# A long-convolution and top-8 mixing kernel: SyncE's order, the place of the filter rows' split, and phases on ScalarE

### What is the reference?

```python
# filter of each channel h, from 64 damped rotating modes n
dtA = A * dt[:, None]                                # A = -exp(log_A_real) + 1j * A_imag
Ct = Cc * (exp(dtA) - 1) / A
K = 2 * einsum('hn,hnl->hl', Ct, exp(dtA[:, :, None] * arange(L))).real
# causal convolution of every channel with its filter, skip, mask by length
y = irfft(rfft(x, n=2*L) * rfft(K, n=2*L)[None], n=2*L)[..., :L] + x * D[:, None]
y = y * (arange(L)[None, :] < length[:, None])[:, None, :]
# router over each row of 1024, top 8 of 64 experts
flat = y.reshape(B * H, L)
scores = softmax(einsum('th,eh->te', flat, router_weight) + router_bias)
w = scores where among the top 8, else 0
out = x + flat * w.sum(-1, keepdims=True) + einsum('te,eh->th', w, expert_bias)
```

### What does the change do?

SyncE: in each group it now writes the filter row first, then stores, then loads the tiles, then sends the next input. VectorE: the low part of the filter row of group g+2 is formed near the end of group g instead of near the start of group g+1, and the tables are made ahead of the first mix instead of behind the second scale. GpSimd: the sums of pairs come first in a group; the three products and the sum for phases and decay are gone from the loop, and one copy of the rates of the next eight channels to a fixed place (`rates_now`) stands in for them. ScalarE: forms the phases channel by channel with a scale per channel (16 activations and two with an offset), takes Exp directly of scaled steps (8 activations instead of one), and rounds pairs ahead of both.

```diff
@@ -131,15 +131,15 @@
         qx = sb("qx", [P, 6, H])
         cb_hi = sb("cb_hi", [P, H], F32R)
         ci = sb("ci", [P, 2, H], I32)
-        turn_hi = sb("turn_hi", [P, H])
-        turn_lo = sb("turn_lo", [P, H])
-        decay = sb("decay", [P, H])
+
+        rates = sb("rates", [P, 3, H])
+        turn_hi, turn_lo, decay = (rates[:, i, :] for i in range(3))
+        rates_now = sb("rates_now", [P, 3, HB])
         coef_own = sb("coef_own", [P, H])
         coef_oth = sb("coef_oth", [P, H])
         ph = sb("ph", [P, HB, NJ])
         ph_int = sb("ph_int", [P, HB, NJ])
         ph_lo = sb("ph_lo", [P, HB, NJ])
-        dec = sb("dec", [P, HB, NI + NA])
         sn = sb("sn", [P, HB, NJ])
         ex = sb("ex", [P, HB, NI + NA])
         w_own = sb("w_own", [P, HB, NA])
@@ -194,7 +194,7 @@
         head_dve = [sem(f"head_dve{i}") for i in range(2)]
         head_act = [sem(f"head_act{i}") for i in range(2)]
         decay_ready = sem("decay_ready")
-        dec_made = sem("dec_made")
+        rates_placed = sem("rates_placed")
         ex_ready = sem("ex_ready")
         tab_pool = sem("tab_pool")
         tab_dve = sem("tab_dve")
@@ -298,20 +298,21 @@
             sp.dma_start(toe_g[0][:, :, :].bitcast(F32), toeplitz[1]).then_inc(g_loaded[0], 16)
 
             def group(g, it, k):
+                if there(g + 1):
+                    write_filter(g + 1)
+                if there(g - 3):
+
+                    sp.wait_ge(final, 2 * g - 4)
+                    sp.dma_start(out[g - 3], zs[(k - 3) % 4][:, :, :, :].rearrange("p c j b -> p (c j b)"))\
+                      .then_inc(out_stored[(k - 3) % 4], 16)
+                if there(g + 1):
+                    load_tiles(g + 1, k + 1)
                 if there(g + 2):
 
                     sp.wait_ge(u_lo_ready, g + 1)
                     if paired(g):
                         sp.wait_ge(s_ready, g)
                     sp.dma_start(us[k % 2][:, :, :, :], x_rev[g + 2]).then_inc(u_loaded[k % 2], 16)
-                if there(g + 1):
-                    write_filter(g + 1)
-                    load_tiles(g + 1, k + 1)
-                if there(g - 3):
-
-                    sp.wait_ge(final, 2 * g - 4)
-                    sp.dma_start(out[g - 3], zs[(k - 3) % 4][:, :, :, :].rearrange("p c j b -> p (c j b)"))\
-                      .then_inc(out_stored[(k - 3) % 4], 16)
                 if there(g - 1):
                     sp.dma_start(xs[(k - 1) % 2][:, :, :, :], x[g - 1]).then_inc(x_loaded[(k - 1) % 2], 16)
 
@@ -334,30 +335,28 @@
             nc.gpsimd.memset(dsk[:, :], 0.0).then_inc(zeros_made, 1)
             nc.gpsimd.memset(tab_w[:, :, :], 0.0).then_inc(zeros_made, 1)
 
-            def phases(nb, c0=0, c1=HB, done=tab_pool):
+            def first_phases(c0, c1, done):
 
                 n = c1 - c0
-                hs = slice(c0, c1) if isinstance(nb, int) and nb == 0 else bass.ts(nb, HB)
-                if not (isinstance(nb, int) and nb == 0):
-
-                    pool.wait_ge(tab_dve, STEPS * nb)
-
-                def along_steps(a, width=NJ):
-                    return a[:, hs].unsqueeze(2).broadcast_to([P, n, width])
-
-                def for_channels(a, width=NJ):
-                    return a[:, 0:width].unsqueeze(1).broadcast_to([P, n, width])
+
+                def along_steps(a):
+                    return a[:, c0:c1].unsqueeze(2).broadcast_to([P, n, NJ])
+
+                def for_channels(a):
+                    return a[:, 0:NJ].unsqueeze(1).broadcast_to([P, n, NJ])
 
                 nc.gpsimd.tensor_tensor(ph[:, c0:c1, :], along_steps(turn_hi), for_channels(st), ALU.mult)\
                   .then_inc(done, 1)
                 nc.gpsimd.tensor_tensor(ph_lo[:, c0:c1, :], along_steps(turn_lo), for_channels(st), ALU.mult)\
                   .then_inc(done, 1)
-                pool.wait_ge(done, 3 * nb + 1)
+                pool.wait_ge(done, 1)
                 nc.gpsimd.tensor_tensor(ph[:, c0:c1, :], ph[:, c0:c1, :], for_channels(off), ALU.add)\
                   .then_inc(done, 1)
-                if not (isinstance(nb, int) and nb == 0):
-                    nc.gpsimd.tensor_tensor(dec[:, c0:c1, :], along_steps(decay, NI + NA), for_channels(st, NI + NA),
-                                            ALU.mult).then_inc(dec_made, 1)
+
+            def place_rates(nb):
+
+                pool.wait_ge(ex_ready, nb)
+                nc.gpsimd.tensor_copy(rates_now[:, :, :], rates[:, :, bass.ts(nb, HB)]).then_inc(rates_placed, 1)
 
             def residual(g, it, k, half):
 
@@ -412,23 +411,17 @@
             pool.wait_ge(steps_loaded, 32)
 
             pool.wait_ge(head_dve[0], 10)
-            phases(0, 2, 4, head_pool)
+            first_phases(2, 4, head_pool)
             pool.wait_ge(head_dve[1], 5)
-            phases(0, 4, HB)
+            first_phases(4, HB, tab_pool)
 
             def group(g, it, k):
+                if paired(g + 1):
+                    add_pairs(g + 1, it + (k + 1) // UNROLL, (k + 1) % UNROLL)
                 if k == 0 and there(g + UNROLL):
-
-                    pool.wait_ge(u_lo_ready, g + 2)
-                    phases(it + 1)
-                if k == 2 and there(g + UNROLL - k):
-
-                    pool.wait_ge(tab_dve, STEPS * it + 2 * STEPS)
+                    place_rates(it + 1)
                 if there(g - 2):
                     residual(g - 2, it, k - 2, 0)
-                if paired(g + 1):
-                    add_pairs(g + 1, it + (k + 1) // UNROLL, (k + 1) % UNROLL)
-                if there(g - 2):
                     residual(g - 2, it, k - 2, 1)
 
             run(pool, group, G - 1)
@@ -488,10 +481,26 @@
                 act.wait_ge(done, STEPS * nb + 5)
                 nc.scalar.activation(sn[:, c0:c1, :], ph[:, c0:c1, :], ACT.Sin, scale=TWO_PI).then_inc(made, 1)
 
+            def phases(nb):
+
+                act.wait_ge(rates_placed, nb)
+                act.wait_ge(tab_dve, STEPS * nb)
+                for part, o in ((0, ph), (1, ph_lo)):
+                    for c in range(HB):
+                        ins = nc.scalar.activation(o[:, c, :], st[:, :], ACT.Copy, scale=rates_now[:, part, c:c + 1])
+                    ins.then_inc(tab_pool, 1)
+                act.wait_ge(tab_pool, 3 * nb + 1)
+
+                nc.scalar.activation(ph[:, :, 0:NI + NA], ph[:, :, 0:NI + NA], ACT.Identity, bias=off[:, 0:1])
+                nc.scalar.activation(ph[:, :, NI + NA:NJ], ph[:, :, NI + NA:NJ], ACT.Identity, bias=off[:, NJ - 1:NJ])\
+                  .then_inc(tab_pool, 1)
+
             def tables(nb):
 
-                act.wait_ge(dec_made, nb)
-                nc.scalar.activation(ex[:, :, :], dec[:, :, :], ACT.Exp).then_inc(ex_ready, 1)
+                act.wait_ge(tab_dve, STEPS * nb)
+                for c in range(HB):
+                    ins = nc.scalar.activation(ex[:, c, :], st[:, 0:NI + NA], ACT.Exp, scale=rates_now[:, 2, c:c + 1])
+                ins.then_inc(ex_ready, 1)
                 sines(nb)
 
             def round_filter(g):
@@ -545,10 +554,12 @@
                     copy_middle(g)
                 if there(g - 1):
                     scale_weights(g - 1)
+                if paired(g + 1):
+                    split_pairs(g + 1)
+                if k == 0 and there(g + UNROLL):
+                    phases(it + 1)
                 if k == 1 and there(g + UNROLL - k):
                     tables(it + 1)
-                if paired(g + 1):
-                    split_pairs(g + 1)
                 if there(g + 2):
                     round_filter(g + 2)
                 if there(g - 1) and there(g + 1):
...
@@ -951,8 +962,6 @@
                     split_pairs(g)
                 masked(g, it, k, 0, 0)
                 if there(g + 1):
-                    if not (isinstance(g, int) and g == 0):
-                        split_filter(g + 1)
                     split(g + 1, k + 1)
                 if isinstance(g, int) and g == 0:
                     dve.wait_ge(expert_hi_ready, 1)
@@ -967,11 +976,11 @@
                     scale(g - 2, k - 2, 0)
                 if there(g - 1):
                     weigh(g - 1)
+                if tables_next and k == 2:
+                    make_tables(it + 1, 0, HB, *steady)
                 if there(g - 2):
                     mix(g - 2, k - 2, 0)
                     scale(g - 2, k - 2, 1)
-                if tables_next and k == 2:
-                    make_tables(it + 1, 0, HB, *steady)
                 masked(g, it, k, 0, 1)
                 if there(g - 2):
                     mix(g - 2, k - 2, 1)
@@ -985,6 +994,8 @@
                     reduce_phases(it + 1, 0, HB, *steady, steps=(0, 1))
                 if there(g - 1):
                     low_weights(g - 1)
+                if there(g + 2):
+                    split_filter(g + 2)
                 if paired(g):
                     masked_evens(g, k)
                 else:
```

(14 more changed lines are left out.)

### What did one profiled run look like?

The page is one execution under the profiler, slowest core; times in us unless marked ns, Lnnn a source line. Parts: engine busy times, 40 slices in busy tenths (PEclk is TensorE's granted clock), DMA queues, the critical chain, the costliest instruction groups (busy, mean ns, idle before and its releaser), DMA issues.

```text
span 633.2 us, 11099 instructions
## 1 busy us (share of the span) xinstructions
PE 574.0 (91%) x3675; PEld 487.0 (77%) x3675; DVE 487.8 (77%) x940; ACT 208.4 (33%) x426; POOL 239.3 (38%) x148
## 2 busy tenths in 40 slices
PE   0698999999999999999989899999999999988996
PEld 0476888888877887788877788778777887877884
DVE  7867877987699876977779776897769886755775
ACT  4116333263324432343322533244223433322110
POOL 2241045433372244633443333712337314223334
PEclk9998999999999999999999999999999999999999
DMA  6377788898888888988888988888898888888853
GB/s 213 96 255 244 282 263 338 316 353 319 308 298 302 318 325 330 339 288 299 294 315 309 344 313 298 286 297 337 314 348 290 292 300 313 336 323 300 313 221 132
DMA packets 69512, 186.14 MB, mean 294 GB/s; under 512 B 8692, under 2 KB 40436, under 8 KB 57332
## 3 DMA queue, kind: packets, MB, share of 16 engines
q1 hardware_dynamic: 69492, 185.89, 81.4%
HBM read 151.14 MB, written 34.73 MB: 294 GB/s over the span
## 4 chain that ended last, share of the span: by engine, by line
DMA 48%; PE 26%; DVE 11%; issue 7%; SPq 7%; POOL 1%; ACT 0%; DVEq 0%
DMA out_dram<-zs 35%; DMA filters<-k_parts 12%; PE y L1080 10%; PE y L1091 7%; SPq L284 3%; PE bank_t L1125 3%; DVE ph_int L624 2%; PE bias_p L1168 2%; SPq L279 1%; SPq L288 1%; PE bias_p L1170 1%; DVE zs L815 1%; DVE k_parts L781 1%; DVE u_lo L787 1%; DMA toe<-filters 1%
## 5 line engine op out<-in xcount | busy, mean ns | idle before, releaser
L367 POOL TENSOR_TENSOR zs<-zs,xs 128x1024 f32<-128x1024 f32 x62 | 148.7, 2400 | 304.6 <-DVE zs L870 183.9
L1080 PE MATMUL y<-u_hi,toe 128*128 128x512 f32 (+3 forms) x768 | 208.3, 346 | 2.1 <-DMA toe<-filters 2.1
L1080 PEld LDWEIGHTS y<-u_hi,toe 128*128 128x128 f32 x768 | 135.9, 191 | 13.3 <-DMA toe<-filters 2.9
L1080 PE MATMUL y<-u_lo,toe 128*128 128x512 f32 (+3 forms) x384 | 132.8, 354 | 0.0
L1091 PE MATMUL y<-u_hi,toe_g 128*128 128x512 f32 x480 | 119.0, 321 | 0.0
L815 DVE TENSOR_TENSOR zs<-y,mask 128x512 f32<-128x512 f32 x68 | 46.6, 687 | 61.5 <-DMA out_dram<-zs 44.4
L1091 PEld LDWEIGHTS y<-u_hi,toe_g 128*128 128x128 f32 x480 | 85.6, 189 | 5.0
L1080 PEld LDWEIGHTS y<-u_lo,toe 128*128 128x128 f32 x384 | 72.7, 189 | 7.7
L870 DVE TENSOR_TENSOR zs<-zs,bias_p 128x1024 f32<-128x1024 f32 x62 | 75.1, 1212 | 3.2 <-PE bias_p L1170 3.2
L1091 PE MATMUL y<-u_lo,toe_g 128*128 128x512 f32 x240 | 77.2, 322 | 0.0
L861 DVE TENSOR_TENSOR zs<-zs,bank_s 128x1024 f32<-128x1024 f32 x62 | 75.0, 1210 | 0.5 <-PE bank_s L1155 0.5
(11 more groups left out here) (154 smaller groups left out, 778.0 us busy)
## 6 DMA issues: line engine op xcount, KB each, us to landing
us<-in_x_rev SPq DMA_DIRECT2D x32, 1024.0 KB, 9.9
toe_g<-filters SPq DMA_DIRECT2D x32, 1024.0 KB, 8.8
xs<-in_x SPq DMA_DIRECT2D x32, 1024.0 KB, 12.9
toe<-filters SPq DMA_DIRECT2D x31, 1024.0 KB, 5.4
out_dram<-zs SPq DMA_DIRECT2D x31, 1024.0 KB, 10.8
toe_f<-filters SPq DMA_DIRECT2D x60, 256.0 KB, 6.5
filters<-k_parts SPq DMA_DIRECT2D x32, 34.0 KB
out_dram<-zs SPq DMA_DIRECT2D x2, 512.0 KB, 2.7
```

The source lines that it names most:

```text
L367: nc.gpsimd.tensor_tensor(zs[k % 4][:, cs, :, :], zs[k % 4][:, cs, :, :], xs[k % 2][:, cs, :, :], ALU.add).then_inc(final, 1)
L1080: ins = nc.tensor.matmul(y[j][:, lo:hi, :], tiles[k % 2][:, part, d * P:(d + 1) * P], u[:, lo - d:hi - d, j, :], start=(n == 0), stop=(n = ...
```

### How long did it take before?

| | us |
|---|---|
| median of 3 runs | 632.92 (631.76 to 633.89) |
| the profiled execution, its own time | 635.42 |
| its span in the trace | 633.2 |
| TensorE matmuls (PE) busy | 574.0 (91%) |
| VectorE (DVE) busy | 487.8 (77%) |
| GpSimd (POOL) busy | 239.3 (38%) |
| ScalarE (ACT) busy | 208.4 (33%) |
| DMA, mean rate over the span | 294 GB/s |

### What was predicted before the run?

The prediction took TensorE, with short stalls, to bound the kernel where the change acts. Its sum was 632.9 - 17 + 2 = 618 us, given as 617 us, range 605 to 632.

### What happened to the run time?

Run time went down by 3.7%.

The kernel with the change took 610.3 us (608.85 to 611.46, 4 runs) against 633.4 us (631.76 to 633.98, 4 runs) of the kernel before: a ratio of 0.9627, 95% interval 0.9602 to 0.9652, so 23 us less. The profiled execution took 608.85 us, with a span of 606.6 us.

A forecast was written before the change was run, and what follows sets the result against it.

The forecast's parts named there:

- TensorE bounds the kernel but stalls shortly: Where the change acts, TensorE sets the pace with short stalls: 17.5 us a group early, 18.6 us later.
- at most 32 us: All 29 groups from 60 to 600 us at TensorE's first pace: 29 x 1.1 = 32 us less.
- the ring: One loop: VectorE's mask waits 44.4 us for the store; splits behind it hold TensorE; some 17 of 21 us expected back.
- the wrong cut: Filter row split a group end earlier, so SyncE's filter write and the store behind it start about 12 us sooner.
- charged 2 us for the activations on ScalarE: Every fourth group on ScalarE: the filter row's round up to 1 us late, at worst 1 us x 7, 2 charged.
- The prediction's rival: DMA burst: u behind the tiles lands 1 us late for ScalarE's split in most groups; about 638 us, slower 0.08.
- 17 us off for the ring: Filter row out of VectorE's store loop: some 17 of 21 us of TensorE's waits gained, nothing from head and tail.
- 2 us back for ScalarE: The 2 us charged because ScalarE's round of the filter row may come late and VectorE stands behind it.
- the first term: The 17 us taken off 632.9 us for TensorE's waits on the split and the mask.

### Why was the prediction right in direction and range, and where its steps missed?

The prediction said 617 us (605 to 632), faster with a chance of 0.86; the time was 610.3 us against 633.4, ratio 0.9627 (0.9602 to 0.9652).

**The main cause.** In the kernel before a ring of dependencies turned once per group: VectorE's first mask, split of the filter row, its write to HBM (4.0 us to land), the sends of the tiles (2.5 us), the store (10.9 us to land), and the mask again, which needs the buffer that is stored. A turn took 18.6 us where TensorE's work takes 17.5. With nothing changed but the store sent ahead of the tiles, the kernel took 617.45 us instead of 634.58, ratio 0.9733 (0.9693 to 0.9773), and the 44.4 us that VectorE had waited for the store were gone. The whole change moves the store in the same way: it went 6.5 us behind the row's write in the kernel before and goes 0.6 us behind it now, and it lands in 5.5 us instead of 10.8.

**What bounds it.** The step was that TensorE bounds the kernel but stalls shortly, and that at most 32 us are to be had. It held: TensorE's instructions in the 76 us from 288 us on rose from 461 to 493, and its waits of 14.4 us for the split of the filter row and 6.2 us for VectorE's masks fell to none and 1.8 us. With the store ahead of the tiles and phases, pairs and tables as in the change, but the input first and the split in its old place, the kernel came to 604.39 us beside 635.29, 31 us less, close to that limit.

**Which part opens the ring.** The prediction saw the ring but named the wrong cut: that the filter row is split a group end earlier, so that the write and the store behind it start 12 us sooner. With the split alone moved the kernel took 633.81 us, ratio 0.9988 (0.9969 to 1.0007). Over 25 turns the row's write went 7.8 us (median) behind the store before it instead of 12.0, so 4.2 us sooner and not 12. And it went into a queue that had just been given 1 MB transfers: the first tile load, which waits for the write to land, came 8.1 us behind it instead of 4.0, which takes the 4.2 us back. VectorE waited 50.9 us for the store from 60 to 575 us, no less than the 41.1 us before.

**What the phases cost.** The prediction charged 2 us for the activations on ScalarE. The activations themselves were sized well: 16 of them took 4.44 us (2.22 and 2.22), the offsets 1.2 us, and ScalarE had that time free: from 60 to 575 us no wait of VectorE for ScalarE's rounding of the filter row is listed. So the 2 us do not show. What the step left out is that operations of VectorE took longer while GpSimd worked beside them. In the kernel before, the choice of the kept scores (`kept`) took 1.85 us in the six groups in which GpSimd formed phases beside it and 0.27 in the others. The negated maximum (`neg_max`) took 0.87 and 0.17. The rounding of the phases (`ph_int`) took 2.63 us where GpSimd added x beside it and 0.56 where GpSimd was idle; after the change the 2.63 are 1.64. Over 24 to 26 groups these three took 43.5 us before and 24.6 after. Against that the low part of the input got longer, from 2.27 to 2.44 us in the mean, 4 us in all; the sums of pairs now run beside it in most groups. The Trainium skill (SBUF — State Buffer, "Who interferes with whom") says that VectorE and GpSimd share a pair of ports under an exclusive lock, and that an instruction of VectorE with two inputs in SBUF contends with one of GpSimd that reads SBUF. The trace agrees for `kept`, which has two such inputs: 1.85 us beside GpSimd's phases and 0.27 without. The port itself is not seen in a trace; that it is the cause is inferred, and for `neg_max` and `ph_int`, which have one input, the reason is left open.

**What this was worth depends on the ring, and which part did it is not shown.** With phases, pairs and tables alone the kernel took 633.16 us, ratio 0.9975 (0.9953 to 0.9996), since VectorE's savings turned mostly into waiting for the store (41.1 us before, 57.9 us with them, both from 60 to 575 us). On top of the store's new place they took the ratio from 0.9733 to 0.9516, with the input sent first in both. That VectorE's shorter operations are the reason is not shown. They were long from the start in the kernel with the store alone (profiled in the fastest of its four runs), and yet TensorE did 1972 instructions in it from 60 to 364 us against 1977 with all three parts; it lost 56 instructions, about 8.7 us at 113 a group of 17.5 us, from 364 to 575 us, where its chain went through the landing of the row's write and the tiles. The sums of pairs first are the untested rival: with them in their old place SyncE waited 69.4 us for them before it could send the input, and sent it 5.8 us ahead of the row's write instead of 10.1. Pairs first were tried by themselves only with the input sent behind the tiles, on top of SyncE's order and the split: 619.23 us, ratio 0.9769 (0.9717 to 0.9821) against 0.9792 (0.9766 to 0.9817), no clear difference. Whether moving the tables ahead of the mix has a part in it was not tried apart.

**The way to a slower time.** The prediction's rival was the input, now sent behind the tiles, landing late for ScalarE's split. It happened and cost something: with SyncE's order and the split but with phases and pairs as before, ScalarE waited 73.6 us for the input, VectorE 27.3 us behind it, and the time was 621.87 us where 609 to 614 us was expected ahead of that run. In the whole change ScalarE still waits 52.1 us and VectorE 9.4 us. The kernel with the input sent first and the split in its old place has the ratio 0.9516 (0.9488 to 0.9543) against 0.9627 (0.9602 to 0.9652) of the whole change, so these two parts together cost about 1.1%, 7 us. Which of the two costs it was not tried apart, and in the profiled executions only 3.4 us of it are seen (603.2 against 606.6 us of span), about 2 of them between 40 and 80 us, where TensorE did 250 instructions and 237.

**The sum.** Forecast: 17 us off for the ring and 2 us back for ScalarE, 618 us by its sum, given as 617. Measured by parts: 17.1 us off for the store's place, about 14 more for the phases, pairs and tables (0.9733 to 0.9516 of 634 us), some 7 back for the input's and the split's place. That the first term came out at its 17 us is luck: the step behind it, the split, gave nothing, and the store's place ahead of the tiles, to which the prediction gave no price, gave it. The other two were missed and partly cancelled.

### What carries over to other kernels?

When several engines wait a little on each other each round, follow one turn of the chain and add it up: if the turn is as long as the period, only a part that shortens that turn gains anything, and whatever speeds up an engine elsewhere returns as idle time in it. The order of sends on one queue is a part of the turn: a store that frees a buffer goes ahead of bulk loads that are not yet needed, and sending a small write earlier gained nothing here, where bulk transfers had been sent just ahead of it. Measure the parts of a change in pairs as well as alone, since here phases, pairs and tables were worth 0.25% by themselves and over 2% behind the store's new place. And look at what differs in the traces of such a pair before one of its differences is called the cause: a moved operation can also release a send.

### What did the runs show of the hardware?

How long a write of 34 KB took to land went with what had been sent just ahead of it on the queue. The tile load that waits for it was sent 3.1 to 4.8 us behind it in the kernel before (median 4.0), 5.7 to 11.2 us with the split alone moved (median 8.1), and the longest of these had several transfers of 1 MB sent in the 6.5 us ahead of the write. In the kernel after it was 2.3 us at the shortest, where no load had been sent for about 11 us.

Operations of GpSimd get longer beside VectorE's too. The copy of 24 values per partition that the change adds took 2.3 us in four of the six times from 60 us on and 0.20 at its shortest. In this row of the kernel after it ends just as the long subtraction of VectorE does (GpSimd, then VectorE):

```profile
312.05 2.33 POOL L359 COPY rates_now<-rates 128x24 f32 x1
```

```profile
312.03 2.28 DVE L798 TENSOR_TENSOR u_lo<-us,u_hi 128x2048 fp32r<-128x2048 f32 x1
```
